# A transformer stage's work in a new order on all engines, and no unread identity products in the rotary attention

## The chip, the cores and the metric

The kernel runs on one Trainium2 chip, one program on all 8 cores. A core has TensorE (PE; its weight loads are shown as PEld), VectorE (DVE), ScalarE (ACT), GpSimd (POOL) and a sync engine (SP) that issues DMAs here. Each engine takes its instructions strictly in program order and waits on semaphores. The metric is device microseconds of the slowest core; lower is better.

## The reference, cut to what matters

The whole network is a chain of eight blocks, each added to the running `x` (2 x 1024 tokens, 128 features) after a layer norm. Every core computes the whole of one batch element up to the last attention. The change touches the second and fourth block (one transformer of two layers, called twice with the same weights) and the fifth (rotary attention).

```python
x = x + mamba(_layernorm(x))
x = x + L0_ffn(_layernorm(x), ...)      # the transformer, first call
x = x + L0_attn_b(_layernorm(x), ...)
x = x + L0_ffn(_layernorm(x), ...)      # the transformer, second call
x = x + L1_attn_a(_layernorm(x), ...)   # rotary attention, 16 heads of 8
...
def _layer(x, ...):                      # twice in a call; 8 heads of 64, window 64
    q, k, v = split(shift_token(x) @ wqkv)
    q = l2norm(q) * qs; k = l2norm(k) * ksc
    q, k = rotary_xpos(q, k)
    x = x + local_attention(q, k, v) @ wo
    h = layernorm(shift_token(x)) * lg + lb
    a, g = split(h @ w1 + b1)
    x = x + (a * gelu(g)) @ w2 + b2
```

## The kernel before

A call of the transformer is cut into 4 **units** `u` (2 layers x 2 groups of 512 tokens), and a unit into 4 **pairs** of heads; `n` counts the 16 pairs of a call and `c = n % 4` is the place in the unit. For each pair the work is: `project(n)` (queries and keys into PSUM banks 0 and 1, two products), ACT's copy `xs` and square `sq` of them (`evacuate`), SP's `swap(n)` (four DMAs that exchange halves of `xs` for the rotation), `norm(n)` (sums of squares on PE into banks 2 and 3), ACT's two steps of the inverse norm, DVE's `rotate_own` (from the banks), `rotate_swapped` (from the DMA's result) and `normalise`, then `scores(n)` on PE (a mask and 36 small products, also into banks 2 and 3), ACT's `exps(n)`, PE's `attend(n)`, DVE's `output(n)` (divides by the sums), PE's transpose `turn(n)` and ACT's copy of it (`turned`). As banks 2 and 3 are shared, `norm(n + 1)` waits for `exps(n)` and `scores(n + 1)` for `normalise(n + 1)`.

What is left of a unit once its four pairs are done (its **tail**) is done between the pairs of the next unit: `outer` (4 products with `wo`), `add_attention`, `centre` and `variance` (layer norm on PE), ACT's inverse deviation, DVE's `scale`, `hidden` (6 products), `gelus` (with two table loads), DVE's three `gate_hidden`, `out_` (3 products) and `add_ffn`. At `c = 3` the values of the next unit are computed (`values(u + 1, 0)` and `1`), ACT copies them to `va` and SP's `shift_values` copies `va` to `vs`, shifted by half a window; `attend` of the next unit reads both.

Nothing plans this at run time: each engine's order is a loop over `n` written out by hand, and each must agree with the others and with `pieces`, which deals out the two pairs of PSUM banks (4 and 5, 6 and 7) in turn. In the loop before, on PE: `turn(n)` is the last step of its own pair, so the next `scores` is behind it; `hidden` lies at `c = 1`, `centre` at the end of `c = 0`, and the two halves of `outer` around `norm` at `c = 0`. A product with 512 fp32 columns is two passes in the profile (`x2`).

The rotary attention (`Rope`) projects, splits queries and keys into bf16 parts, stores them to DRAM and loads them back in another layout. PE then computes 44 products `row(r)`, each reduced to a maximum by DVE; the maxima of the first 32 are transposed (`turn_maxima(0)`), copied by ACT and sent by four DMAs (L1786) into the row that `scores(0, 0)` waits for (`maxima_loaded`). The main loop over `z` and `j` follows. `warm(count, width)` (L1855) issues products into bank 6 that nothing reads: 18 of 512 columns before the rows, one of 256 columns after each of the 44 rows, and 4 of 512 columns before the main loop.

Of the kernel before, what the change touches and what calls it, by code (L numbers as in the profile page):

```python
# [23 lines left out]
GW = 512  # L24
# [26 lines left out]
HC = 3  # L51
# [34 lines left out]
def build(nc, ins, out):  # L86
    ctx = ExitStack()
    with ctx:
# [625 lines left out]

        def ahead(n):

            u, c = divmod(n, CH)
            return n % PAIRS + 2 < PAIRS and c != CH - 2 and not (u % UNITS and c == 1)

        class Transformer:  # L720
# [20 lines left out]
            def pieces(self, k):  # L741
                first, last = k * PAIRS, (k + 1) * PAIRS - 1
                u = first // CH
                yield "v", u, 0
                yield "v", u, 1
                for n in range(first, last + 1):
                    u, c = divmod(n, CH)
                    tail, more = u % UNITS > 0, c == CH - 1 and n < last
                    if tail and c == 0:
                        yield "wo", u - 1, 0  # L750
                    if more:
                        yield "v", u + 1, 0
                    yield "o", n, 0
                    if tail and c == 0:
                        yield "mean", u - 1, 0
                    if tail and c == 1:
                        yield "hid", u - 1, 0
                        yield "hid", u - 1, 1
                    if tail and c == 2:
                        yield "out", u - 1, 0  # L760
                    if more:
                        yield "v", u + 1, 1
                    yield "turn", n, 0
# [33 lines left out]
            def sp(self, sp, k):  # L797
# [51 lines left out]
            def pe(self, pe, k):  # L849
# [18 lines left out]
                def project(n):  # L868
                    u, c = divmod(n, CH)
                    pe.wait_ge(self.shifted, 2 * u + 2)  # L870
                    need(pe, self.rot_done, 3 * n - 2)
                    if c == 3:
                        need(pe, self.u_done, HC * u if u % UNITS else 0)
# [78 lines left out]
                def hidden(u, i):  # L952
                    if i == 2:
                        b = self.PROJ
                        pe.wait_ge(self.rot_done, 3 * min(CH * u + CH + 2, (k + 1) * PAIRS - 1) + 1)
                    else:
                        b = take("hid", u, i)
# [24 lines left out]
                for n in range(first, last + 1):  # L982
                    u, c = divmod(n, CH)
                    tail, more = u % UNITS > 0, c == CH - 1 and n < last
                    scores(n)
                    late = more or tail and c == CH - 2
                    if tail and c == 0:
# [3 lines left out]
                    if late:  # L991
                        project(n + 1)
                    if more:
                        values(u + 1, 0)
                    if late:
                        attend(n)
                    if n < last:
                        norm(n + 1)
                    if not late:
                        attend(n)  # L1000
                    if tail and c == 0:
                        outer(u - 1, 1)
                    if tail and c == 1:
                        for i in range(3):
                            hidden(u - 1, i)
                    if tail and c == 2:
                        out_(u - 1)
                    if more:
                        values(u + 1, 1)
# [14 lines left out]
            def act(self, a, k):  # L1024
# [63 lines left out]
                for n in range(first, last + 1):  # L1088
                    u, c = divmod(n, CH)
                    tail, more = u % UNITS > 0, c == CH - 1 and n < last  # L1090
                    exps(n)
                    if tail and c == 1:
                        inverse_deviation(u - 1)
                    if more or tail and c == CH - 2:
                        evacuate(n + 1)
                    if more:
                        values(u + 1, 0)
                    if n < last:
                        inverse_norm(n + 1)
                    if more:  # L1100
                        values(u + 1, 1)
                    if tail and c == 1:
                        gelus(u - 1)
                    if ahead(n):
                        evacuate(n + 2)
                    if tail and c == 0:
                        square_centred(u - 1)
                    turned(n)
# [5 lines left out]
            def dve(self, v, k):  # L1114
# [89 lines left out]
                normalise(first)  # L1204
                for n in range(first, last + 1):
                    u, c = divmod(n, CH)
                    tail = u % UNITS > 0
                    if n < last:
                        rotate_own(n + 1)
                    if tail and c == 1:  # L1210
                        scale(u - 1)
                    if c >= CH - 2:
                        output(n)
                    if n < last:
                        rotate_swapped(n + 1)
                        normalise(n + 1)
# [4 lines left out]
                    if tail and c == 1:  # L1221
                        for j in (2, 0, 1):
                            gate_hidden(u - 1, j)
# [489 lines left out]
        class Rope:  # L1713
# [130 lines left out]
            def pe(self, pe):  # L1844
# [19 lines left out]
                warm(18, GW)  # L1864
# [436 lines left out]
```

## Time and profile before

| | us |
|---|---|
| median of 2 runs | 1215.57 (1213.74 to 1217.39) |
| the profiled execution, its own time | 1215.21 |
| its span on the slowest core (core 1) | 1213.4 |
| spans of the 8 cores | 1204.1 to 1213.4 |
| first transformer call, first to last `exps` start | 189.87 to 397.25 |
| second transformer call, the same | 500.66 to 705.07 |
| rotary attention, first row to first score | 779.45 to 814.31 |

All rows are of core 1. Times are microseconds from the start of the span. A row of the timeline gives the start, the duration, the engine, the line, the operation, output <- input, shapes, the number of instructions merged, and in brackets the idle time of the engine just before with what ended it.

### The profile page before, as it was taken

To read this page: it belongs to the slowest core of one execution; us is meant where nothing else is said; L and a number is where in the kernel's file an instruction comes from. 1 tells how busy PE (TensorE), PEld (TensorE's weight loads), DVE (VectorE), ACT (ScalarE), POOL (GpSimd) and SP (SyncE) were. 2 spreads that over 40 slices of the span, in tenths; PEclk is the share of its full clock that TensorE was granted. 3 is DMA by queue.
4 is the path that set the end of the run, shared out by engine and by line. 5 is a ranking of instruction groups with operands and counts; after the bars stand their busy time and mean duration, and the time that the engine had idled before them with its cause. 6 is when DMAs were issued, how large, how long until landed. Compare 5 with 4: busy or idle time off the path is not lost.

```text
span 1213.4 us, 14904 instructions; the slowest of 8 cores (1204.1 to 1213.4 us)
## 1 busy us (share of the span) xinstructions
PE 991.0 (82%) x5785; PEld 495.5 (41%) x5785; DVE 610.7 (50%) x901; ACT 549.1 (45%) x745; POOL 124.8 (10%) x101
## 2 busy tenths in 40 slices
PE   5679766879788667878888767799999996599996
PEld 2336423434334223333434333362222222288885
DVE  1569745345454331444445433388888823533341
ACT  2423225555555223554555532116766782345452
POOL 1147841000000040000000003000000002100000
PEclk9879978889898978998989888899999999789999
DMA  7100023303131000322303101740000002200000
GB/s 219 55 1 1 1 95 79 75 19 84 35 77 29 1 14 9 83 57 50 83 19 88 27 9 69 130 70 1 1 1 1 1 1 79 40 1 1 1 1 8
DMA packets 19608, 48.97 MB, mean 40 GB/s; under 512 B 5209, under 2 KB 11793, under 8 KB 17681
## 3 DMA queue, kind: packets, MB, share of 16 engines
q1 hardware_dynamic: 19538, 48.01, 16.7%
q8 instruction: 47, 0.77, 0.3%
q14 instruction: 23, 0.19, 0.1%
HBM read 21.46 MB, written 1.72 MB: 19 GB/s over the span
## 4 chain that ended last, share of the span: by engine, by line
PE 59%; DVE 17%; ACT 7%; DMA 6%; issue 5%; SPq 4%; POOL 2%; POOLq 0%; DVEq 0%; ACTq 0%
PE ps L1913 5%; PE ps L1414 4%; PE ps L1883 4%; PE ps L1438 4%; PE ps L1900 4%; PE ps L961 4%; PE ps L876 3%; DMA xw<-xs 3%; PE ps L898 3%; SPq L808 3%; DVE ab L1141 2%; PE ps L885 2%; DVE ab L1138 2%; PE ps L864 2%; PE ps L1855 2%
## 5 line engine op out<-in xcount | busy, mean ns | idle before, releaser
L2040 DVE TENSOR_REDUCE ra_mx<-ps 128x1 f32<-128x512 f32 x256 | 162.1, 686 | 47.4 <-PE ps L1883 47.4
L1985 ACT ACTIVATE ra_pt<-ps 128x1024 f32<-128x1024 f32 x128 | 123.8, 1024 | 42.8 <-PE ps L1900 42.7
L1883 PE MATMUL ps<-ra_ks,ra_qs 72*128 72x512 bf16 x256 | 90.8, 386 | 8.4 <-DMA ra_ks<-parts 7.5
L1900 PE MATMUL ps<-ra_qs,ra_ks 73*128 73x512 bf16 x256 | 75.6, 380 | 4.7 <-ACT ra_pt L1985 4.5
L1130 DVE TENSOR_TENSOR ab<-ps,rot 128x1024 f32<-128x1024 f32 x32 | 39.2, 1225 | 78.1 <-ACT xs L1040 43.1
L885 PE MATMUL ps<-sq,headw 64*64 64x512 f32 x256 | 63.4, 613 | 14.4 <-ACT pt L1055 8.7
L961 PE MATMUL ps<-xcf,wl 128*128 128x512 f32 x96 | 57.9, 756 | 17.8 <-DVE otok L1158 12.1
L876 PE MATMUL ps<-hA,wl 128*128 128x512 f32 x128 | 65.0, 632 | 6.4 <-DVE nT L203 6.4
L1913 PE MATMUL ps<-ra_pt,ra_vc 128*32 128x512 f32 x512 | 68.2, 605 | 0.6 <-ACT ra_pt L1985 0.6
L1138 DVE TENSOR_TENSOR ab<-xw,rot 128x1024 f32<-128x1024 f32 x32 | 39.1, 1223 | 55.2 <-DMA xw<-xs 55.2
L1048 ACT ACTIVATE ps<-ps,cols 128x1024 f32<-128x1024 f32 x32 | 34.9, 1091 | 59.8 <-PE ps L885 59.8
L1414 PE MATMUL ps<-cm_qm,cm_kk 128*128 128x32 f32 (+7 forms) x256 | 55.7, 328 | 4.0 <-DVE cm_bm L1643 4.0
L1055 ACT ACTIVATE pt<-ps 128x1024 f32<-128x1024 f32 x32 | 32.8, 1025 | 52.5 <-PE ps L898 52.0
L1527 ACT ACTIVATE cm_pt<-ps 128x64 f32<-128x64 f32 (+3 forms) x64 | 26.3, 410 | 62.8 <-PE ps L1422 62.7
L1040 ACT ACTIVATE xs<-ps 128x1024 f32<-128x1024 f32 x32 | 32.8, 1025 | 43.1 <-PE ps L876 43.1
L1438 PE MATMUL ps<-cm_pt,cm_vc 128*128 128x32 f32 (+7 forms) x256 | 50.5, 325 | 0.0
L1883 PEld LDWEIGHTS ps<-ra_ks,ra_qs 72*128 72x128 bf16 x256 | 21.0, 97 | 71.5 <-DVE ra_mx L2040 36.0
L1414 PEld LDWEIGHTS ps<-cm_qm,cm_kk 128*128 128x128 f32 x256 | 42.4, 196 | 11.9 <-issue 8.0
L1855 PE MATMUL ps<-ra_wo,ident 128*128 128x256 f32 (+1 forms) x132 | 47.1, 465 | 0.0
L1148 DVE SCALAR_TENSOR_TENSOR qk<-ps,ab 128x1024 f32<-128x1024 f32 x32 | 39.2, 1225 | 11.4 <-ACT ps L1050 8.4
L921 PEld LDWEIGHTS ps<-vs,pt 128*64 128x64 f32 x512 | 32.3, 137 | 30.2 <-issue 24.3
L514 ACT ACTIVATE m_ev<-ps 128x512 f32<-128x512 f32 x32 | 19.1, 598 | 55.1 <-PE ps L400 55.1
(266 smaller groups left out, 1828.1 us busy)
## 6 DMA issues: line engine op xcount, KB each, us to landing
xw<-xs SPq DMA_DIRECT2D x128, 128.0 KB, 2.3
vs<-va SPq DMA_DIRECT2D x8, 520.0 KB, 4.5
rot<-in_rot SPq DMA_DIRECT2D x2, 2048.0 KB, 16.3
wl<-in_wl SPq DMA_DIRECT2D x2, 1606.5 KB, 15.8
vs<-va SPq DMA_DIRECT2D x8, 390.0 KB, 5.9
ra_qs<-parts SPq DMA_DIRECT2D x12, 192.0 KB
parts<-ra_pc SPq DMA_DIRECT2D x6, 256.0 KB, 2.2
cm_w<-in_cm_w SPq DMA_DIRECT2D x1, 1536.0 KB, 7.0
```

Of the source, the lines that this page charges most:

```text
L876: mm = pe.matmul(bank[self.PROJ + j], wl[:, self.layer(u), w:w + P], hA[:, self.layer(u), u % NG * GW:(u % NG + 1) * GW], start=True, stop ...
L885: mm = pe.matmul(bank[self.NORM + j][r, :], headw[r, :], sq[r, j, :], start=True, stop=True)
L961: mm = pe.matmul(bank[b + x], wl[:, self.layer(u), w:w + P], xcf[:, :], start=True, stop=True)
L1138: v.tensor_tensor(ab[:, 1, :, :], xw[:, :, :], rotl[l][:, 1, :, g * GW:(g + 1) * GW], ALU.mult)\
L1414: mm = pe.matmul(bank[e % 2][:, c0:c0 + q1 - q0], self.kk[:, n % 2, h, j * P:(j + 1) * P], self.qm[:, n % 2, h, q0:q1], start=h == 0, stop ...
L1438: mm = pe.matmul(bank[4 + u % 2][:, self.head_cols(h, q0 - base, q1 - base)], self.vc[:, n % 2, j, h, :], self.pt[:, e % 3, h * self.qw:h ...
L1855: pe.matmul(bank[6][:, 0:width], ident[:, :], self.wo[:, :, :].rearrange("p u f -> p (u f)")[:, 0:width], start=True, stop=True)
L1883: pe.matmul(bank[b], self.qs[0:self.TERMS, u, h, q0:q0 + P], self.ks[0:self.TERMS, u, h, a * GW:(a + 1) * GW], start=True, stop=True)\
L1900: mm = pe.matmul(bank[h], self.ks[0:self.TERMS + 1, u, h, j * P:(j + 1) * P], self.qs[0:self.TERMS + 1, u, h, half * GW:(half + 1) * GW], ...
L1913: mm = pe.matmul(bank[6][32 * h:32 * h + 32, :], self.vc[:, u, j, h, :], self.pt[:, e % 4, h % 2, :], start=j == 0, stop=j == TB - 1, skip ...
L1985: a.activation(self.pt[:, e % 4, :, :], ps[:, 2 * pair:2 * pair + 2, :], ACT.Exp, scale=float(RD) ** -0.5)\
L2040: v.tensor_reduce(self.mx2[:, z % 2, k:k + 1], bank[self.at("row", r)], AX_X, ALU.max).then_inc(self.max_done, 1)
```

## The change

The order of the two transformer calls is changed on every engine. `turn(n - 1)` and its copy now come right after `scores(n)` and `exps(n)`, one pair later than before. `centre` moves to `c = 1`, `hidden` with the gelus and gates to `c = 2`, both halves of `outer` to the end of `c = 0`, `out_` to the end of `c = 2`. A pair `c = 3` that is not the call's last (`near`) runs its own order: project, attend, values, norm, project, values. `project(n + 2)` is now also done ahead at `c = 1` of units with a tail. DVE puts `output(n)` behind `normalise(n + 1)` except in a `near` pair and does `rotate_own` a pair earlier. SP issues both swaps of a `near` pair ahead of `shift_values`; ACT copies the second half of the values after the second `evacuate`. No computation of the transformer is added or left out. In the rotary attention all `warm` products are gone. The parts of the diff that bear on the order (those of `pieces` and of the bank waits follow from it):

```diff
+        def near(n):
+            return n % CH == CH - 1 and (n + 1) % PAIRS > 0
         def ahead(n):
-            u, c = divmod(n, CH)
-            return n % PAIRS + 2 < PAIRS and c != CH - 2 and not (u % UNITS and c == 1)
+            return n % PAIRS + 2 < PAIRS and n % CH != CH - 2
...
             def sp(self, sp, k):
-                    if c == CH - 1 and n < last or u % UNITS and c == CH - 2:
+                    if near(n):
                         swap(n + 1)
-                    if c == CH - 1 and n < last:
-                        shift_values(u + 1)
                     if ahead(n):
                         swap(n + 2)
+                    if near(n):
+                        shift_values(u + 1)
...
             def pe(self, pe, k):
                     scores(n)
-                    late = more or tail and c == CH - 2
-                    if tail and c == 0:
-                        outer(u - 1, 0)
+                    if n > first:
+                        turn(n - 1)
+                    if tail and c == 1:
+                        centre(u - 1)
+                    if tail and c == 2:
+                        for i in range(3):
+                            hidden(u - 1, i)
+                    if near(n):
+                        project(n + 1)
+                        attend(n)
+                        values(u + 1, 0)
+                        norm(n + 1)
+                        project(n + 2)
+                        values(u + 1, 1)
+                        continue
+                    if n < last:
+                        norm(n + 1)
                     if tail and c == 1:
                         variance(u - 1)
...
+                    attend(n)
                     if ahead(n):
                         project(n + 2)
                     if tail and c == 0:
-                        centre(u - 1)
-                    turn(n)
+                        outer(u - 1, 0)
+                        outer(u - 1, 1)
+                    if tail and c == 2:
+                        out_(u - 1)
+                turn(last)
...
             def dve(self, v, k):
+                rotate_own(first + 1)
                 for n in range(first, last + 1):
-                    if n < last:
+                    if near(n):
                         rotate_own(n + 1)
-                    if tail and c == 1:
-                        scale(u - 1)
-                    if c >= CH - 2:
                         output(n)
+                    if tail and c == 2:
+                        for j in (2, 0, 1):
+                            gate_hidden(u - 1, j)
                     if n < last:
                         rotate_swapped(n + 1)
+                        if tail and c == 1:
+                            scale(u - 1)
                         normalise(n + 1)
-                    if c < CH - 2:
+                    if not near(n):
                         output(n)
+                    if n + 2 <= last and c != CH - 2:
+                        rotate_own(n + 2)
                     if tail and c == 0:
                         add_attention(u - 1)
...
         class Rope:
-                def warm(count, width):
-                    for _ in range(count):
-                        pe.matmul(bank[6][:, 0:width], ident[:, :], self.wo[:, :, :].rearrange("p u f -> p (u f)")[:, 0:width],
-                                  start=True, stop=True)
...
-                warm(18, GW)
...
                     row(r)
-                    warm(1, GW // 2)
...
-                warm(4, GW)
```

## Rows read from the trace of the kernel before

**Rows 1.** Busy time per stretch (clock, DMA share last): the rotary main loop
```profile
815.00:1023.00 208.00, 194.70 (x1025) 56.32 (x1023) 145.26 (x240) 142.41 (x165) 6.96 (x8) 1.00 0.03 8
```

**Rows 2.** Timeline of ACT, `exps` at the ends of units, both calls
```profile
189.87 1.03 ACT L1055 ACTIVATE pt<-ps 128x1024 f32<-128x1024 f32 x1 [3.43 <-PE ps L898]
...
236.51 1.03 ACT L1055 ACTIVATE pt<-ps 128x1024 f32<-128x1024 f32 x1
...
281.85 1.02 ACT L1055 ACTIVATE pt<-ps 128x1024 f32<-128x1024 f32 x1 [3.05 <-PE ps L898]
...
294.52 1.02 ACT L1055 ACTIVATE pt<-ps 128x1024 f32<-128x1024 f32 x1
...
397.25 1.03 ACT L1055 ACTIVATE pt<-ps 128x1024 f32<-128x1024 f32 x1 [3.03 <-PE ps L898]
...
500.66 1.02 ACT L1055 ACTIVATE pt<-ps 128x1024 f32<-128x1024 f32 x1 [1.16 <-PE ps L898]
...
705.07 1.02 ACT L1055 ACTIVATE pt<-ps 128x1024 f32<-128x1024 f32 x1 [3.04 <-PE ps L898]
```

**Rows 3.** Timeline, one pair without a tail (unit 0 of the first call)
```profile
201.10 1.03 ACT L1055 ACTIVATE pt<-ps 128x1024 f32<-128x1024 f32 x1 [0.90 <-PE ps L898]
202.27 1.93 PE L885 MATMUL ps<-sq,headw 64*64 64x512 f32 x8 [1.25 <-ACT pt L1055]
...
206.49 1.23 DVE L1148 SCALAR_TENSOR_TENSOR qk<-ps,ab 128x1024 f32<-128x1024 f32 x1 [1.32 <-ACT ps L1050]
...
208.69 0.63 PE L930 MATMUL ps<-ident,otok 128*128 128x128 f32 x4 [1.50 <-DVE otok L1158]
...
209.16 0.59 PE L893 MATMUL ps<-maskb,identb 128*128 128x512 bf16 x2
...
210.85 1.02 ACT L1055 ACTIVATE pt<-ps 128x1024 f32<-128x1024 f32 x1 [0.90 <-PE ps L898]
```

**Rows 4.** Timeline, steps of a tail: `outer`, layer norm, rotation, gates
```profile
254.49 0.69 ACT L1069 ACTIVATE sqf<-ps,cols 128x512 f32<-128x512 f32 x1
...
257.06 1.22 DVE L1138 TENSOR_TENSOR ab<-xw,rot 128x1024 f32<-128x1024 f32 x1
...
259.64 1.23 DVE L1148 SCALAR_TENSOR_TENSOR qk<-ps,ab 128x1024 f32<-128x1024 f32 x1
...
267.20 1.41 DVE L1183 SCALAR_TENSOR_TENSOR uh<-ps,wl,gl 128x512 f32<-128x512 f32 x2 [0.57 <-PE ps L961]
...
401.12 3.60 PE L938 MATMUL ps<-oT,wl 128*128 128x512 f32 x8
```

**Rows 5.** Timeline, the shifted values of unit 1 and the steps after
```profile
233.56 0.50 SPq L814 DMA_DIRECT2D vs<-va  x1
...
240.72 0.24 PE L921 MATMUL ps<-vs,pt 128*64 128x65 f32 x1 [0.52 <-DMA vs<-va]
...
241.81 1.98 PE L938 MATMUL ps<-oT,wl 128*128 128x512 f32 x4
```

**Rows 6.** Busy time per stretch, an idle PE and the stretch after
```profile
245.60:248.60 3.00, 0.00 (x0) 0.00 (x0) 2.90 (x6) 1.88 (x2) 0.00 (x0) 1.00 0.30 67
248.70:252.00 3.30, 3.29 (x8) 1.68 (x8) 1.22 (x1) 0.92 (x2) 0.00 (x0) 0.50 0.44 97
```

**Rows 7.** Timeline, rotary attention from the first row to the first score
```profile
779.45 0.59 PE L1883 MATMUL ps<-ra_ks,ra_qs 72*128 72x512 bf16 x1 [7.54 <-DMA ra_ks<-parts]
...
784.96 18.30 DVE L2040 TENSOR_REDUCE ra_mx<-ps 128x1 f32<-128x512 f32 x28 [0.35 <-PE ps L1883]
...
806.05 2.54 SPq L1786 DMA_DIRECT2D ra_qs<-ra_mt  x4
...
814.31 0.60 PE L1900 MATMUL ps<-ra_qs,ra_ks 73*128 73x512 bf16 x2
```

**Rows 8.** Busy time per stretch, around the transfer of the maxima
```profile
800.00:807.00 7.00, 7.00 (x34) 4.88 (x33) 6.92 (x13) 0.27 (x1) 0.00 (x0) 1.00 0.61 118
...
810.00:811.50 1.50, 1.50 (x7) 1.04 (x6) 1.33 (x3) 0.00 (x0) 0.00 (x0) 1.00 0.00 0
```

More of the change, by code:

```diff
@@ L747, in pieces @@
                     u, c = divmod(n, CH)
-                    tail, more = u % UNITS > 0, c == CH - 1 and n < last
+                    tail = u % UNITS > 0
+                    if n > first:
+                        yield "turn", n - 1, 0
+                    if tail and c == 1:
+                        yield "mean", u - 1, 0
+                    if tail and c == 2:
+                        yield "hid", u - 1, 0
+                        yield "hid", u - 1, 1
+                    yield "o", n, 0
+                    if near(n):
+                        yield "v", u + 1, 0
+                        yield "v", u + 1, 1
                     if tail and c == 0:
                         yield "wo", u - 1, 0
-                    if more:
-                        yield "v", u + 1, 0
-                    yield "o", n, 0
-                    if tail and c == 0:
-                        yield "mean", u - 1, 0
-                    if tail and c == 1:
-                        yield "hid", u - 1, 0
-                        yield "hid", u - 1, 1
                     if tail and c == 2:
                         yield "out", u - 1, 0
-                    if more:
-                        yield "v", u + 1, 1
-                    yield "turn", n, 0
+                yield "turn", last, 0
                 u = last // CH
@@ L871, in project @@
                     need(pe, self.rot_done, 3 * n - 2)
-                    if c == 3:
-                        need(pe, self.u_done, HC * u if u % UNITS else 0)
+                    if c == 0 and n % PAIRS and (u - 1) % UNITS:
+                        pe.wait_ge(self.u_done, HC * (u - 1))
                     for j in range(2):
@@ L983, in pe @@
                     u, c = divmod(n, CH)
-                    tail, more = u % UNITS > 0, c == CH - 1 and n < last
+                    tail = u % UNITS > 0
                     scores(n)
-                    late = more or tail and c == CH - 2
-                    if tail and c == 0:
-                        outer(u - 1, 0)
+                    if n > first:
+                        turn(n - 1)
[14 more added lines that the diff above has]
+                        norm(n + 1)
                     if tail and c == 1:
                         variance(u - 1)
[L991 to L996, printed above, removed]
-                    if n < last:
[L998 to L1009, printed above, removed]
+                    attend(n)
                     if ahead(n):
@@ L1089, in act @@
                     u, c = divmod(n, CH)
-                    tail, more = u % UNITS > 0, c == CH - 1 and n < last
+                    tail = u % UNITS > 0
                     exps(n)
+                    if n > first:
+                        turned(n - 1)
+                    if tail and c == 1:
+                        square_centred(u - 1)
+                    if tail and c == 2:
+                        gelus(u - 1)
+                    if near(n):
+                        evacuate(n + 1)
+                        values(u + 1, 0)
+                        inverse_norm(n + 1)
+                        evacuate(n + 2)
+                        values(u + 1, 1)
+                        continue
+                    if n < last:
+                        inverse_norm(n + 1)
                     if tail and c == 1:
                         inverse_deviation(u - 1)
[L1094 to L1103, printed above, removed]
                     if ahead(n):
                         evacuate(n + 2)
-                    if tail and c == 0:
-                        square_centred(u - 1)
-                    turned(n)
+                turned(last)
                 u = last // CH
@@ L1207, in dve @@
                     tail = u % UNITS > 0
-                    if n < last:
+                    if near(n):
                         rotate_own(n + 1)
-                    if tail and c == 1:
-                        scale(u - 1)
-                    if c >= CH - 2:
                         output(n)
+                    if tail and c == 2:
+                        for j in (2, 0, 1):
+                            gate_hidden(u - 1, j)
                     if n < last:
                         rotate_swapped(n + 1)
+                        if tail and c == 1:
+                            scale(u - 1)
                         normalise(n + 1)
-                    if c < CH - 2:
+                    if not near(n):
                         output(n)
+                    if n + 2 <= last and c != CH - 2:
+                        rotate_own(n + 2)
                     if tail and c == 0:
                         add_attention(u - 1)
-                    if tail and c == 1:
-                        for j in (2, 0, 1):
-                            gate_hidden(u - 1, j)
                     if tail and c == 2:
```

2 lines of the change are left out of this document (1 added, 1 removed).

## The prediction

> **What bounds the kernel now.** I first read the busy time per stretch. No engine fills a transformer call; the rotary main loop is a different case, with PE busy in 194.7 of 208 us at full clock [rows 1]. So I took the timeline of each engine and measured a call by its `exps`: the first call needs 207.4 us from the first to the last, the second 204.4 [rows 2]. Unit 0 takes 46.6 us, unit 1 58.0, units 2 and 3 up to the last `exps` 102.7, and a pair `c = 3` in between 12.7.
>
> In a pair without a tail the bound is a chain through all engines, because `norm(n + 1)` and `scores(n + 1)` use the banks that `exps(n)` and `normalise(n + 1)` hold [rows 3]: `exps` to `norm` 1.17 us, `norm` to `normalise` 4.22, `normalise` itself 1.23, the mask to the next `exps` 1.69. That makes 8.3 us, yet the period is 9.75. The reader should find the rest between 207.72, the end of `normalise`, and 209.16, the mask: PE stands at `turn(n)`, which waits 1.50 us for DVE's `output(n)`. Pairs with a tail are bound by the same chain with the tail's steps put into it in series. In the rotary attention PE waits 7.54 us for the load of `ra_ks`, then 35 us pass from the first row to the first score [rows 7].
>
> **The change, part by part.** I count from the start of the mask of a pair to that of the next, at full clock. Passes of 512 fp32 columns cost 3.60 / 8 = 0.45 us [rows 4].
>
> *Pair without a tail.* `turn(n - 1)` has its input long before and lies in PE's wait for `exps(n)`. It costs nothing as long as that wait (1.25 us [rows 3]) is longer than its 0.47. `output` is behind `normalise`, off the chain. With 0.05 us from `normalise` to the mask, estimated, the period is 1.17 + 4.22 + 1.28 + 1.69 = 8.4; I take 8.5, since the swapped halves now arrive just about when they are needed. Next late is the chain itself.
>
> *Near pair, `c = 3`.* `project(n + 1)` waits for `add_ffn`, which DVE now begins after `output` (the 0.97 us from the end of `normalise` to `turn` [rows 3]) and not before it. 12.67 + 0.97 = 13.65. Where there is no tail the project only has `turn` ahead of it, +0.47: 13.1.
>
> *`c = 0`.* Here the change adds a wait that I count against it. ACT copies the second half of the values behind a second `evacuate` (two activations of 1.0 us), and SP issues four swaps ahead of `shift_values`. Counted from its own mask, the shift is issued 2.5 us later than before. Before, 7.16 us passed from its first issue (233.56) to the `attend` that waited for it (240.72), which was 5.9 us after the mask, and that wait was only 0.52 us, as half of `outer` filled the time [rows 5]. Now `attend` starts at 5.9 + 2.5 = 8.4, and PE, done with `norm` at 4.8, stands for 3.6 us. Queued behind the waiting `attend` on PE are `project(n + 2)` and all of `outer`; DVE's `output`, `rotate_own` and `add_attention` wait for these. So 8.4 + 1.1 (`attend`, 240.72 to 241.81 [rows 5]) + 1.8 (`project`, 4 passes) + 3.6 (`outer`, 8 passes) = 15.0. Unit 2 needs no third part of the shift, so I take 14.3.
>
> *`c = 1`.* Scores 1.7, `turn` 0.47 and `centre` 0.9 end at 3.05; `norm` starts there, and ACT's inverse norm ends 4.2 later, at 7.25. Only then does ACT take the inverse deviation; from its first step to DVE's next rotation it is 254.49 to 257.06 = 2.57 [rows 4]. DVE runs `scale` ahead of `normalise`, which is thus late: 9.8. The next mask is at 11.1.
>
> *`c = 2`.* `hidden` has moved here: 2.15 + 12 x 0.45 = 7.5 on PE. Then gates 1.41 plus 0.15 for the wait, 9.1, then `rotate_swapped` to `normalise` 259.64 - 257.06 = 2.58, 11.7, mask at 13.0. PE itself is ready after `norm`, `attend` and `out_` (6 passes) at 13.2. I take 13.1.
>
> A full unit with a tail is 15.0 + 11.1 + 13.1 + 13.65 = 52.8 against 58.0, at full clock throughout. That is not what will be granted.
>
> *The clock.* Before, PE idle from 245.6 to 248.6 was followed by a stretch at 0.50 (1.2 GHz) in which 3.3 us of busy PE did half the work: 1.65 us lost [rows 6]. Such losses are inside the 58.0 but not inside my 52.8. The idle 3.6 us of `c = 0` is longer than the row's and sits ahead of work that PE bounds; I charge 2.2 (one loss and a third, as a fall may outlast the next stretch). The idle 2.3 us at the end of `c = 1`, ahead of `hidden`, is shorter: 1.0. Bounds for both together are 0 and 5. Unit 0 ends `c = 2` with such a gap too: 1.2.
>
> *Sum of a call.* The first pair of the first call took 201.10 - 189.87 = 11.2, less the 1.4 of the turn: 9.8. Unit 0 is 9.8 + 8.5 + 8.5 + 13.1 + 1.2 = 41.1, gain 5.5. Unit 1 is 52.8 + 3.2 = 56.0, gain 2.0. Units 2 and 3 are 52.1 + 39.2 + 6.2 = 97.5, gain 5.2. Call one gains 12.7. In call two the first pair isn't slow, so it needs 1.4 less, but it starts from 204.4: gain 11.2. What follows the last `exps` keeps its order of waits: nothing. Together 23.9 us.
>
> *The 18 wide `warm` products.* They lie ahead of the 7.54 us wait for a DMA [rows 7], which doesn't look at PE: nothing, either way.
>
> *The 44 narrow and 4 wide ones.* Before, 28 reductions took 18.30 us, 0.65 each, the pace of PE, and the first four rows were slower. Without the fill DVE sets the pace, at most 0.65, so the maxima should be issued some 3 us before 806.05. The DMA engines were 0.61 busy from 800 to 807 with loads issued long before, and idle from 810 [rows 8]. Whether the maxima pass these loads no row shows. The bounds for the first score are 807 (issue alone decides) and 810 (the loads do), against 814.31: a gain of 4.3 to 7.3. I take 809, so 5.3, nearer to the loads. Against that, PE is now idle for most of each row, so the main loop, which PE bounds [rows 1], will start at 1.2 GHz: one to two stretches like that of rows 6, 1.65 to 3.3; I take 2.5. Net 2.8, bounds 1.0 and 5.6.
>
> The page "DMA: Bandwidth & Descriptors" of the Trainium skill (Queues, rings and completion order) says that each DMA engine consumes the descriptors of a ring in order; by that the maxima wait for the loads, the first score is at 810, and the sum would be 1190. The page "TensorE: Matmul & The Clock Gate" (HAM oscillation — how this bites in real kernels) says that waits between bursts put TensorE back to its lower rate and each burst begins cold; it speaks against removing the fill, and the stretch at 0.50 agrees.
>
> **Sum.** 23.9 + 2.8 = 26.7. The profiled execution took 1215.2 against a median of 1215.6, so it stands for the runs: 1215.2 - 26.7 = 1188.5, forecast 1189.
>
> **The rivals.**
>
> *The clock is held.* If the gaps of `c = 0` and `c = 1` don't bring it down, 6 x 3.2 + 2 x 1.2 = 21.6 us come on top: 1167. For it: units are denser. Against it: rows 6 show a fall after a shorter gap than 3.6 us. Chance 0.15.
>
> *The gaps take more.* Losses at the bound of 5 per unit instead of 3.2, and a fall in pairs that I took as safe, two more per unit of 1.65: 6 x 1.8 + up to 8 x 1.65 = 11 to 24, giving 1200 to 1213. The same page of the skill (A second HAM failure mode) has short, frequent idle times between groups make the clock oscillate; by it the time would be this one. Against it, PE idled 1.25 and 1.50 us within 9.75 [rows 3] and the four transposes after still took 0.63, full rate. Chance 0.2, with small waits that my hand count missed.
>
> *The transformer gains nothing and only the fill counts.* If the moved steps cost what the chain gives back, 1215.2 - 2.8 = 1212. Chance 0.06.
>
> *Slower: the shifted values.* Place: `attend` at `c = 0`, six times. Its data come 7.16 us after the first issue now [rows 5]; with swaps in flight ahead of them, they may take longer, and PE has nothing else to do. From 4.4 us more the gain is gone (26.7 / 6); were the transfer twice as long, 6 x 7.2 = 43, giving 1232, and over 2% slower from 8.5 us more each, 1240. For it: transfers share the DMA engines. Against it: these swaps are nearly landed by then. Chance 0.04 for over 2% slower.
>
> **How the numbers follow.** My own case has 0.55, with 1180 to 1199 as its own range. About 2% (24 us, 1191.3) is what a measurement of this kernel can tell from no change, and my case straddles that: 0.37 of its 0.55 below. With the held clock 0.15, faster by over 2% is 0.52; slower 0.04; the rest, 0.44, within. The range, 1166 to 1210, reaches to the held clock and into the denser falls.
>
> **What would show it.** `exps` starts 8.4 to 8.6 us apart in unit 0; `turn` directly after `scores` with no wait for `otok`; `attend` at `c = 0` waiting some 3.5 us for `vs<-va`; pairs of about 15, 11, 13 and 13.7 us with two stretches at 0.50 per unit; the first rotary score 4 to 7 us sooner after the first row, with the main loop's first products slow. I am wrong if `c = 0` doesn't wait, if `c = 1` is nearer 16 than 11, or if the clock doesn't fall.

## The result and the profile after

| | before | after |
|---|---|---|
| median of the runs, us | 1215.45 (1212.24 to 1283.96, 10 runs) | 1198.66 (1185.71 to 1222.01, 11 runs) |
| the profiled execution, its own time | 1215.21 | 1185.71 |
| its spans, slowest core and range | 1213.4 (from 1204.1) | 1183.9 (from 1174.0) |

The ratio after to before is 0.9826, 95% interval 0.9789 to 0.9863: faster by 1.7%. The interval, 1.4% to 2.1%, leaves open whether it is the 2% at which the prediction drew its line. The ratios and the spans compared below leave out executions and cores that a disturbance on the chip, which any kernel meets, slowed at a lower granted clock; here they leave eight of the 11 runs after, median 1193.3 us, and eight of the ten before, median 1214.45 us.

I cut both traces at the same events and took the mean of the 8 cores:

| stage, us | before | after | difference |
|---|---|---|---|
| first call, first to last `exps` | 204.8 | 189.0 | -15.8 |
| second call, the same | 206.0 | 190.9 | -15.1 |
| first rotary row to first score | 34.7 | 30.9 (26.5 to 33.7) | -3.8 |
| rotary main loop, first to last score | 190.9 on each core | 197.5 (194.5 to 202.2) | +6.6 |

Rows of after are of core 0, the slowest. Lines moved: `exps` is L1058, `rows` L1884, the first score L1901. ACT's timeline, `exps` that begin a unit or end a call, answering to [rows 2]:

```profile
195.83 1.02 ACT L1058 ACTIVATE pt<-ps 128x1024 f32<-128x1024 f32 x1 [1.17 <-PE ps L902]
...
236.56 1.02 ACT L1058 ACTIVATE pt<-ps 128x1024 f32<-128x1024 f32 x1 [0.94 <-PE ps L902]
...
290.49 1.02 ACT L1058 ACTIVATE pt<-ps 128x1024 f32<-128x1024 f32 x1 [0.97 <-PE ps L902]
...
382.69 1.02 ACT L1058 ACTIVATE pt<-ps 128x1024 f32<-128x1024 f32 x1 [3.16 <-PE ps L902]
```

Unit 0 takes 40.7 us, unit 1 53.9, and units 2 and 3 up to the last `exps` 92.2. Period by period from `exps` to `exps` the call is 8.4, 8.5, 10.5, 13.3; then 16.6, 11.0, 12.9, 13.4; 14.4, 11.0, 12.9, 13.4; 16.6, 11.0, 12.9.

In the mean over the 8 cores and both calls, the pairs `c = 0` to `3` of a unit with a tail took 16.9, 15.3, 12.7 and 12.7 us before and take 16.6, 11.0, 13.0 and 13.4 now. So the gain in these units is all at `c = 1`, the pair that `hidden` has left; unit 0 gives another 4.1 us per call. No run moves `hidden` alone: that its move makes the gain at `c = 1` is argued, not shown.

A pair without a tail, the timeline answering to [rows 3]:

```profile
204.05 0.66 PE L934 MATMUL ps<-ident,otok 128*128 128x128 f32 x4
204.20 1.02 ACT L1058 ACTIVATE pt<-ps 128x1024 f32<-128x1024 f32 x1 [0.29 <-PE ps L902]
...
205.37 1.94 PE L889 MATMUL ps<-sq,headw 64*64 64x512 f32 x8 [0.66 <-ACT pt L1058]
...
209.74 1.23 DVE L1154 SCALAR_TENSOR_TENSOR qk<-ps,ab 128x1024 f32<-128x1024 f32 x1
...
211.02 0.11 PEld L897 LDWEIGHTS ps<-maskb,identb 128*128 128x128 bf16 x2 [1.55 <-DVE qk L1154]
211.12 0.69 DVE L1164 TENSOR_TENSOR otok<-ps,rden 128x512 f32<-128x512 f32 x1
...
211.25 0.38 PE L897 MATMUL ps<-maskb,identb 128*128 128x512 bf16 x1 [0.95 <-DVE qk L1154]
```

The transpose (L934) now runs without a wait, in front of PE's 0.66 us wait for `exps`. The mask's weights load at 211.02, right after `normalise` ends at 210.97, and its products run while `output` (L1164) is still going. (One of its two products has no record here.)

`c = 0` of unit 1 in the timeline, answering to [rows 5]:

```profile
236.27 0.59 SPq L818 DMA_DIRECT2D vs<-va  x1
...
243.47 0.24 PE L925 MATMUL ps<-vs,pt 128*64 128x65 f32 x1 [3.81 <-DMA vs<-va]
...
244.85 3.32 PE L880 MATMUL ps<-hA,wl 128*128 128x512 f32 x4
...
248.00 3.60 PE L942 MATMUL ps<-oT,wl 128*128 128x512 f32 x8
...
253.17 1.02 ACT L1058 ACTIVATE pt<-ps 128x1024 f32<-128x1024 f32 x1 [3.02 <-PE ps L902]
```

The busy time per stretch, `c = 0` and then the end of `c = 1`, answering to [rows 6] (PE, PEld, DVE, ACT, POOL, granted clock, DMA share, GB/s):

```profile
239.70:243.40 3.70, 0.00 (x0) 0.00 (x0) 1.97 (x2) 2.17 (x2) 0.00 (x0) 1.00 0.60 151
244.20:247.50 3.30, 3.30 (x18) 1.70 (x14) 0.90 (x2) 0.00 (x0) 0.00 (x0) 0.50 0.02 5
247.60:251.50 3.90, 3.90 (x10) 1.66 (x10) 1.22 (x1) 1.94 (x2) 0.00 (x0) 1.00 0.29 64
...
260.50:262.60 2.10, 0.00 (x0) 0.11 (x2) 2.03 (x5) 1.92 (x2) 0.00 (x0) 1.00 0.00 0
264.60:268.20 3.60, 3.60 (x10) 1.60 (x9) 0.00 (x0) 3.57 (x6) 0.00 (x0) 1.00 0.18 40
```

The forecast wait is there, 3.81 us long, and it brings the clock to 0.50 once: `project` takes 3.32 us where 1.98 is its time at full clock. The 2.1 us gap at the end of `c = 1` is there as well, and `hidden` after it runs at 1.00.

The rotary attention, the timeline of PE and SP, answering to [rows 7]:

```profile
747.73 20.50 PE L1884 MATMUL ps<-ra_ks,ra_qs 72*128 72x512 bf16 x35 [23.11 <-DMA ra_ks<-parts]
769.85 2.54 SPq L1794 DMA_DIRECT2D ra_qs<-ra_mt  x4
781.43 1.01 PE L1901 MATMUL ps<-ra_qs,ra_ks 73*128 73x512 bf16 x2 [7.19 <-DMA ra_qs<-ra_mt]
787.49 1.94 PE L1914 MATMUL ps<-ra_pt,ra_vc 128*32 128x512 f32 x8
```

The busy time per stretch there, answering to [rows 1, 8]:

```profile
747.70:768.50 20.80, 20.50 (x35) 3.62 (x35) 20.08 (x35) 0.00 (x0) 0.00 (x0) 0.50 0.79 98
774.00:781.00 7.00, 0.24 (x1) 0.00 (x0) 1.37 (x3) 0.00 (x0) 0.00 (x0) 0.50 0.35 63
782.00:800.00 18.00, 18.00 (x54) 4.30 (x51) 9.30 (x14) 8.18 (x8) 0.00 (x0) 0.50 0.00 0
801.00:819.00 18.00, 17.56 (x99) 5.03 (x98) 15.37 (x27) 12.39 (x14) 0.00 (x0) 1.00 0.01 2
```

The maxima are issued 22.1 us after the first row, against 26.6 before. The new thing is the third stretch: PE is busy in all 18 us and does 54 products, in the next 18 us it does 99. The loop starts at 1.2 GHz and stays there for 19 us.

### The profile page after: what moved, and what is told of

The parts are those of the page before. It is cut to its first block and busy times, and to the rows that moved or that the text cites. A ratio compares the mean times of both kernels' runs of the same rounds, so it can differ in the third digit from the quotient of the medians.

```text
span 1183.9 us, 14599 instructions; the slowest of 8 cores (1174.0 to 1183.9 us)
## 1 busy us (share of the span) xinstructions
PE 958.0 (81%) x5612; PEld 467.0 (39%) x5653; DVE 606.1 (51%) x901; ACT 544.2 (46%) x745; POOL 125.0 (11%) x101
## 5 line engine op out<-in xcount | busy, mean ns | idle before, releaser
L1884 PE MATMUL ps<-ra_ks,ra_qs 72*128 72x512 bf16 x256 | 102.1, 436 | 24.7 <-DMA ra_ks<-parts 23.1
L1901 PE MATMUL ps<-ra_qs,ra_ks 73*128 73x512 bf16 x256 | 79.3, 396 | 11.8 <-DMA ra_qs<-ra_mt 7.2
L880 PE MATMUL ps<-hA,wl 128*128 128x512 f32 x128 | 73.6, 703 | 6.7 <-DVE nT L203 6.4
L1914 PE MATMUL ps<-ra_pt,ra_vc 128*32 128x512 f32 x512 | 70.8, 626 | 0.6 <-ACT ra_pt L1984 0.6
L1884 PEld LDWEIGHTS ps<-ra_ks,ra_qs 72*128 72x128 bf16 x256 | 21.7, 100 | 109.4 <-DVE ra_mx L2039 54.0
L1058 ACT ACTIVATE pt<-ps 128x1024 f32<-128x1024 f32 x32 | 32.8, 1024 | 66.7 <-PE ps L902 66.7
L925 PE MATMUL ps<-vs,pt 128*64 128x65 f32 x512 | 39.1, 233 | 22.9 <-DMA vs<-va 21.7
L925 PEld LDWEIGHTS ps<-vs,pt 128*64 128x64 f32 x512 | 34.7, 146 | 48.1 <-issue 48.1
L965 PE MATMUL ps<-xcf,wl 128*128 128x512 f32 x96 | 46.1, 633 | 5.7 <-DVE xcf L1183 5.7
L1154 DVE SCALAR_TENSOR_TENSOR qk<-ps,ab 128x1024 f32<-128x1024 f32 x32 | 39.1, 1223 | 16.4 <-ACT ps L1053 15.3
L1422 PEld LDWEIGHTS ps<-cm_qm,cm_kk 128*128 128x128 f32 x256 | 42.0, 194 | 11.9 <-issue 8.0
```

The lines of the kernel that those rows point to most:

```text
L925: mm = pe.matmul(bank[b + h][w * HALF:(w + 1) * HALF, t * (DH + 1):(t + 1) * (DH + 1)], pt[:, h, t * P + w * HALF:t * P + (w + 1) * HALF], ...
L965: mm = pe.matmul(bank[b + x], wl[:, self.layer(u), w:w + P], xcf[:, :], start=True, stop=True)
L1422: mm = pe.matmul(bank[e % 2][:, c0:c0 + q1 - q0], self.kk[:, n % 2, h, j * P:(j + 1) * P], self.qm[:, n % 2, h, q0:q1], start=h == 0, stop ...
L1884: pe.matmul(bank[b], self.qs[0:self.TERMS, u, h, q0:q0 + P], self.ks[0:self.TERMS, u, h, a * GW:(a + 1) * GW], start=True, stop=True)\
L1901: mm = pe.matmul(bank[h], self.ks[0:self.TERMS + 1, u, h, j * P:(j + 1) * P], self.qs[0:self.TERMS + 1, u, h, half * GW:(half + 1) * GW], ...
L1914: mm = pe.matmul(bank[6][32 * h:32 * h + 32, :], self.vc[:, u, j, h, :], self.pt[:, e % 4, h % 2, :], start=j == 0, stop=j == TB - 1, skip ...
```

## The experiments

"Fill" is short for the three groups of unread products. Every ratio is to executions of the kernel before that were made beside the run.

### order_only and no_fill_only: the two halves of the change

`order_only` is the changed kernel with all the fill; `no_fill_only` is the kernel before without it, that is, with this edit:

```diff
-                warm(18, GW)
...
                     row(r)
-                    warm(1, GW // 2)
...
-                warm(4, GW)
```

> The new order with all the unread products of the rotary attention kept. If the order alone is worth what the two calls' spans show (15.8 and 15.1 us on the mean of the cores) and dropping the fill costs time, this runs at 1215.4 - 31 = 1184 to 1185 us, ahead of the changed kernel's median, its rotary main loop takes 190.9 us on every core, and its runs lie within some 5 us of each other. If the rival holds, that dropping the fill is worth a few us and the spread of the changed kernel comes from the new order, this runs at 1199 to 1204 us with the same spread of 15 us.

> The old order, without the unread products. If the main loop starts at 1.2 GHz and stays there for 8 to 24 us of full work, as in the changed kernel, its profile shows about +3 us between the first row of the rotary attention and the loop's end, and the timed runs are 5 to 20 us slower than before, spread over more than 10 us: 1220 to 1235. If the rival holds, that the fill only held up the first score, it is 3 to 8 us faster: 1207 to 1212.

`order_only`: median 1224.83 us (1197.2 to 1239.88, 7 runs), no ratio, so the 1184 to 1185 us of the expectation were neither met nor refuted. Its undisturbed cores (0, 1, 4, 5) have spans of 1171.8 to 1180.2 us, in the mean 1176.6 against 1207.1 for the same cores before and 1180.4 after. Their calls take 187.9 to 194.4 and 190.0 to 192.4 us, row to score 34.1 to 35.4, the loop 190.9. `no_fill_only`: median 1237.68 us (1220.88 to 1313.08, 12 runs), ratio 1.0072 (1.0016 to 1.0128): slower, by less than 2%. Its calls are as before, row to score is 28.1 to 32.0, and the loop 194.4 to 202.3. Busy time per stretch of its core 5, after the first score and later:

```profile
808.00:826.00 18.00, 18.00 (x54) 4.44 (x53) 9.30 (x14) 8.01 (x8) 0.00 (x0) 0.50 0.00 0
833.00:851.00 18.00, 17.55 (x97) 5.09 (x90) 15.01 (x25) 11.99 (x16) 0.00 (x0) 1.00 0.00 1
```

So the new order makes all of the gain, and taking the fill out costs time in either order, by the same slow stretch.

### turn_only: the moved transpose by itself

```diff
                     scores(n)
+                    if n > first:
+                        turn(n - 1)
...
-                    turn(n)
+                turn(last)
```

> The old order and the fill, with one step moved: the transpose of a pair and its copy come after the scores of the next pair. If the gain of the new order in pairs without a tail is the 1.4 us for which the mask stood behind the transpose, pairs of unit 0 take 8.4 us instead of 9.75 and the kernel gains 5 to 12 us: 1204 to 1210. If the rival holds, that the order of hidden and outer products matters more, the pairs with a tail stay at 17, 15.7, 12.7 and 12.7 us and the gain is below 5 us.

Median 1220.57 us (1211.37 to 1271.12, 12 runs), ratio 0.9964 (0.9909 to 1.002): no difference. The calls take 204.9 and 206.7 us in the mean, as before. ACT's timeline of its core 0, unit 0:

```profile
198.68 1.02 ACT L1059 ACTIVATE pt<-ps 128x1024 f32<-128x1024 f32 x1 [0.29 <-PE ps L900]
207.22 1.02 ACT L1059 ACTIVATE pt<-ps 128x1024 f32<-128x1024 f32 x1 [0.46 <-PE ps L900]
219.17 1.02 ACT L1059 ACTIVATE pt<-ps 128x1024 f32<-128x1024 f32 x1 [6.61 <-PE ps L900]
```

The period is the new one, 8.5 us, where pairs have no tail. At the end of the unit and in tails nothing is left of it: core 3 has 12.0 and 14.3, then 16.5, 15.6, 13.1, 13.1, where it had 12.0 and 14.2, then 16.9, 15.7, 12.7, 12.7 before. The rival of the expectation held. The gain needs steps of the tail moved too.

### outer_first_fill and shift_first_fill: the wait at c = 0, cured in two ways

`outer_first_fill` is the changed kernel with the fill and `outer` ahead of `attend` (DVE's `add_attention` and `pieces` follow); `shift_first_fill` has the fill and, in a near pair, the order of before for the shift (SP shown; PE's and ACT's second half of the values follow):

```diff
+                    if tail and c == 0:
+                        outer(u - 1, 0)
+                        outer(u - 1, 1)
                     attend(n)
                     if ahead(n):
                         project(n + 2)
-                    if tail and c == 0:
-                        outer(u - 1, 0)
-                        outer(u - 1, 1)
...
                     if near(n):
                         swap(n + 1)
+                        shift_values(u + 1)
                     if ahead(n):
                         swap(n + 2)
-                    if near(n):
-                        shift_values(u + 1)
```

> The new order and the fill, with both halves of the outer projection ahead of the attend that waits for the shifted values at c = 0, and DVE's addition ahead of the output. If PE's idle time there is all the wait for the shifted values, the 3.6 us of outer fill it: pairs at c = 0 fall from 14.4 to 16.6 us to 11 to 12, the clock doesn't fall there, and the kernel gains 6 x 3.6 to 6 x 5.2 us more: 1153 to 1163. If the rival holds, that something else is as late (the copy of the transposes, the rotated halves), c = 0 stays above 14 us and the time near 1180.

> The new order and all the fill, but in a near pair the second half of the values is computed and copied ahead of the second projection, and its shift issued ahead of the second swap, as before. If attend at c = 0 waits for the shifted values alone, the wait falls by 2 to 2.5 us: pairs at c = 0 take 12 to 14 us instead of 14.4 to 16.6, and a call 186 us or less instead of 190. If the rival holds, that the swap then lands late behind the shift and takes the wait's place, c = 0 stays at 14 to 17 us.

`outer_first_fill`: median 1175.76 us (1158.95 to 1257.6, 6 runs), ratio 0.9547 (0.942 to 0.9674), calls of 176 to 180 us, `c = 0` at 11.6 to 12.0. `shift_first_fill`: median 1192.54 (1163.94 to 1206.95, 5 runs), no ratio; on undisturbed cores spans of 1154.6 to 1163.5, calls of 179.6 to 183, `c = 0` at 11.8 to 12.6 and `c = 1` at 11.8 to 13.4, up from 11.0. PE's timeline at `c = 0`, unit 1, core 0, of `outer_first_rows`, which has the same order (below):

```profile
235.56 3.70 PE L942 MATMUL ps<-oT,wl 128*128 128x512 f32 x8
...
239.49 0.24 PE L925 MATMUL ps<-vs,pt 128*64 128x65 f32 x1 [0.23 <-DMA vs<-va]
...
240.57 1.99 PE L880 MATMUL ps<-hA,wl 128*128 128x512 f32 x4
```

The same of `shift_first_fill`:

```profile
238.36 0.24 PE L924 MATMUL ps<-vs,pt 128*64 128x65 f32 x1 [1.39 <-DMA vs<-va]
...
239.44 1.98 PE L879 MATMUL ps<-hA,wl 128*128 128x512 f32 x4
241.26 3.60 PE L941 MATMUL ps<-oT,wl 128*128 128x512 f32 x8
```

In both the wait shrinks and `project` runs at its full rate, 1.98 us. The wait and the clock that it costs are together worth some 4 us per unit with a tail (a call of 189 us becomes one of 177, three such units). Filling it with `outer` is the better cure: `c = 1` stays at 10.8 to 11.9.

The clock still falls, in another place. Busy time per stretch of core 3 of `outer_first_rows`, the end of `c = 1` in unit 1 and the start of `c = 2`:

```profile
256.00:257.80 1.80, 0.00 (x0) 0.00 (x0) 1.76 (x4) 1.80 (x2) 0.00 (x0) 1.00 0.00 0
258.80:262.10 3.30, 3.30 (x38) 2.66 (x31) 1.01 (x1) 1.87 (x3) 0.00 (x0) 0.50 0.52 116
```

Over its 8 cores, 27 of the 48 gaps of 2.0 to 2.2 us at this place are followed by a fall, 3 of 48 in the changed kernel. So `c = 2` takes 13.5 us in the mean instead of 13.0.

### outer_first, outer_first_last4, outer_first_rows: which unread products count

The order of `outer_first_fill` with no fill, with only `warm(4, GW)`, and with only `warm(1, GW // 2)` after each row.

> The new order with outer ahead of attend, without any unread product in the rotary attention. If the fill matters only through the clock of the rotary main loop, the transformer calls take 177 to 180 us as with the fill, the first rotary score comes 26 to 34 us after the first row instead of 35, and the loop takes 194 to 203 us instead of 190.9: a profile 2 to 5 us above the 1160 us of the kernel with the fill, and more in some runs. If the rival holds, that the loop's slow clock depends on what the transformer did before, the loop takes 190.9 us.

> The same with only the 4 wide unread products between the rows and the main loop. If the clock rises with any 7 us of full work of 128-row fp32 products and the loop's own products are what doesn't raise it, the loop starts at full clock and takes 191 to 192 us, and the first score comes 28 to 34 us after the first row: 1 to 5 us better than with all the fill. If the rival holds, that the idle PE in the rows decides, the loop still starts slow and takes 194 to 203 us.

> The same with only the 44 narrow unread products, one behind each row. If the clock is held by the fill in the rows, all rows but the first few and the loop run at full clock: 190.9 us for the loop, the first score 31 to 33 us after the first row, as the 4 wide products (3.5 us) no longer stand ahead of it, so 1 to 4 us better than all the fill. If the rival holds, that the wait for the maxima's transfer lets the clock fall again, the loop takes 194 us or more.

| | median, us | ratio | row to score | main loop |
|---|---|---|---|---|
| `outer_first` | 1175.12 (1170.18 to 1247.33, 4 runs) | 0.9631 (0.951 to 0.9752) | 27.8 to 32.5 | 195.0 to 202.3 on undisturbed cores |
| `outer_first_last4` | 1182.0 (1153.77 to 1243.21, 6 runs) | none | 31.2 to 32.5 | 190.9 on cores 0 to 5 |
| `outer_first_rows` | 1158.83 (1154.12 to 1178.62, 5 runs) | 0.9487 (0.9369 to 0.9604) | 30.9 to 33.5 | 190.9, one core 192.4 |

The last column leaves out cores 4 and 5 of `outer_first` (215.0 and 208.9 us) and 6 and 7 of `outer_first_last4` (205.3). The rival of the first expectation failed, as did those of the other two: either group alone keeps the loop at full clock. `outer_first_rows` has the shortest median of all kernels here; that it is ahead of `outer_first_last4`, whose fastest run took 1153.77 us against 1154.12, is not shown.

### fill_last and both_rows

`both_rows` is `outer_first_rows` with the edit of `shift_first_fill`. `fill_last` is the changed kernel with one line back:

```diff
+                warm(4, GW)
```

> The changed kernel with only the 4 wide unread products back, just ahead of the rotary main loop; the 18 and the 44 stay out. Theory: the changed kernel loses in the main loop because its first products run at 1.2 GHz (194.5 to 202.2 us per core against 190.9, mean 6.6 us more), and the 4 products alone bring the clock up before the first score. Then the loop takes 190.9 us on undisturbed cores, the first row to the first score stays at 27 to 34 us (mean about 31), the calls stay at 189 and 191 us, and the time is some 6 us under that of the changed kernel: about 1192, ratio to before 0.977 to 0.98. Rival: the cold start comes from the transformer's new order and the missing 44 products together, and 4 products are too few behind it: the loop still takes 194 to 202 us and the time stays at about 1199. Third: the 4 products stand in the wait for the maxima and delay the first score by their 3.5 to 7 us; then the loop is 190.9 but the way to the first score is 34 us or more and nothing is gained.

> The best version so far (outer products ahead of attend at c = 0, 44 narrow products kept, median 1158.8) with the values and their shift moved ahead of the second project and its swaps again in the near pair. Theory (the shifted values are off the path once outer is ahead of attend): the version without this has only 0.9 us of waits for vs left in the whole run, so nothing is won at c = 0; the step project(n + 2) comes later, so c = 1 goes from 11.0 to 11.8 us six times as in the earlier run with that order, and the time is 1160 to 1165. Rival (what is left at c = 0 is still the late shift and the falls of the clock that follow it, 7 to 18 us at 1.2 GHz in a call): the c = 0 pairs go from 11.7 to about 11.0 and the stretches at half clock shrink, and the time is 1150 to 1156, ratio 0.94 to 0.945.

`fill_last`: median 1181.19 us (1179.07 to 1248.87, 7 runs), ratio 0.9716 (0.9689 to 0.9744). PE's timeline of core 0:

```profile
762.95 4.39 PE L1890 MATMUL ps<-ra_ks,ra_qs 72*128 72x512 bf16 x8 [0.33 <-DVE ra_mx L2046]
767.14 5.19 PE L1863 MATMUL ps<-ra_wo,ident 128*128 128x512 f32 x8
772.17 0.60 PE L1907 MATMUL ps<-ra_qs,ra_ks 73*128 73x512 bf16 x2
```

Busy time per stretch of the rows, the four wide products and the first 18 us of the loop:

```profile
740.80:761.80 21.00, 20.56 (x36) 3.67 (x36) 20.28 (x36) 0.00 (x0) 0.00 (x0) 0.50 0.78 108
767.20:772.10 4.90, 4.90 (x9) 1.96 (x8) 1.27 (x3) 0.00 (x0) 0.00 (x0) 0.68 0.20 39
772.20:790.20 18.00, 18.00 (x100) 5.51 (x102) 15.83 (x28) 12.74 (x15) 0.00 (x0) 1.00 0.00 1
```

The rows run at 0.50 as in the changed kernel. Within the four wide products the clock rises, and the first score takes 0.60 us and not 1.01. The loop is 190.9 us on all 8 cores; row to score is 31.0 to 33.0, mean 32.1, 1.2 more than without them. The theory held, but the time is 11 us below the 1192 that it gave: it counted the 6.6 us of the mean core, and the slowest core gained 12.4 (below).

`both_rows`: median 1178.59 us (1166.85 to 1230.67, 6 runs), ratio 0.9662 (0.9612 to 0.9711). Cores 2 to 5 of the profiled execution have spans of 1146.5 to 1158.1 against 1143.0 to 1151.9 for the same cores of `outer_first_rows`. Their `c = 0` is 11.6 to 12.2 against 11.6 to 11.9, and `c = 1` 11.5 to 13.1 against 10.8 to 11.9. Once `outer` fills the wait, an earlier shift gains nothing and the later `project` costs a little, as the first theory had it. That rests on these four cores; the 1160 to 1165 us that the theory gave did not come.

## Why the prediction was right, and where it was not

The forecast of 1189 (2.2% faster, range 1166 to 1210) stands against 1198.66 and a ratio of 0.9826. The direction and the chain were right. Two terms were mis-sized, with opposite signs, and the step from one execution to the median failed. That the mean core gained just what was forecast is luck.

**Chain terms, right.** Plain pair 8.5 us, measured 8.4 and 8.5. Shift to `attend` 7.16 us, carried over from [rows 5], measured 243.47 - 236.27 = 7.20; the wait 3.6, measured 3.81. `c = 1` 11.1 against 11.0, `c = 2` 13.1 against 12.9, near pair 13.65 against 13.4; `c = 0` of unit 2 14.3 against 14.4 where the clock held. `outer_first_fill` and `shift_first_fill` show that the wait, with the clock that it cost, was the cause of the 16.6. Unit 0 was less exact: its first pair in the second call takes 8.4 to 10.4 us over the cores, not 8.4 throughout, and its pair `c = 2` 8.9 to 10.9 where the sum has 8.5 + 1.2.

**Clock charge in a unit, too large.** I charged 2.2 at `c = 0` and 1.0 at `c = 1`. Against my full-clock figures `c = 0` of core 0 lost 1.6, 0 and 1.6 us in the first call and 1.7, 2.8 and 2.6 in the second (16.7, 17.1, 17.6), mean 1.7. `c = 1` lost nothing, though its gap of 2.1 us is there. That is 6 x (0.5 + 1.0) = 9 us, about what the calls gained beyond the forecast (30.9 against 23.9). I had a row for a gap of 3.0 us [rows 6] and none for a shorter one, though the trace of before has it. Busy time per stretch of its core 1, the idle time ahead of `hidden` at `c = 1` and the work after:

```profile
259.80:261.70 1.90, 0.00 (x0) 0.00 (x0) 1.87 (x3) 1.61 (x3) 0.00 (x0) 1.00 0.00 0
262.40:265.70 3.30, 3.30 (x6) 1.22 (x5) 0.00 (x0) 0.63 (x1) 0.00 (x0) 0.50 0.02 5
```

So a gap of 2.0 us was followed by a fall, in 36 of 48 cases over the 8 cores. A charge of 1.0 was fair by that trace, and that it came to nothing in the changed kernel (3 of 48) no row of before could tell. Nor does a longer gap always bring a fall. The same view of the changed kernel, core 0, the wait for the shifted values in unit 2:

```profile
293.60:296.80 3.20, 0.00 (x0) 0.01 (x1) 1.71 (x2) 2.18 (x2) 0.00 (x0) 1.00 0.48 133
297.00:303.00 6.00, 6.00 (x44) 3.12 (x42) 2.04 (x4) 1.94 (x2) 0.00 (x0) 1.00 0.15 35
```

The length of a gap alone does not decide; what else does, no run shows.

**The 18 wide products, right.** PE now waits 23.11 us where it waited 7.54, and the way from the last `exps` to the first row is 71.2 us in the mean, 72.6 before.

**First score, a little too large.** Taken 5.3 us sooner, bounds 4.3 to 7.3; measured 3.8 in the mean, below the lower bound, and from 1.0 on core 0 to 8.2 on core 1 against the mean before. The issue of the maxima came 4.5 us earlier, where I had some 3. What follows depends on the loads. On core 0 the DMA engines were still 0.35 busy between 774 and 781, and the maxima landed at the end of that. Busy time per stretch of core 1, where the loads were over by 768:

```profile
763.00:765.00 2.00, 1.26 (x4) 0.29 (x3) 2.00 (x4) 0.27 (x1) 0.00 (x0) 0.50 0.51 119
767.00:769.00 2.00, 2.00 (x4) 0.31 (x3) 2.00 (x4) 0.00 (x0) 0.00 (x0) 0.50 0.06 18
769.20:787.20 18.00, 18.00 (x55) 4.64 (x54) 10.46 (x16) 8.20 (x8) 0.00 (x0) 0.50 0.00 0
```

There the first score came at 769.22 with no wait at all, 4.4 us after the issue at 764.85. So the maxima do stand behind the loads when these are late. The DMA packets show it too: on core 0 the 16 packets of 256 bytes that carry the maxima, issued at 769.85, start between 779.15 and 779.91, and the last 8192-byte packet of the loads starts at 779.30; on no core does the first of the 16 start more than 1.4 us ahead of that last one. The statement from "DMA: Bandwidth & Descriptors" of the Trainium skill (Queues, rings and completion order) on which the prediction leaned, that a ring's descriptors are consumed in order, agrees with 11.6 us on core 0 against 4.4 on core 1.

**Cold start of the main loop, the term that was mis-sized most.** I took "one to two stretches like that of rows 6", 2.5 us, bounds 1.65 to 3.3. It cost 3.6 to 11.3 us, mean 6.6, above the upper bound on every core. The fall was right; its length was not. I assumed that a loop which PE bounds brings the clock back as the busy stretches of the transformer do. It did not for 8 to 24 us after the first score. With it the removal of the fill is a loss of 6.6 - 3.8 = 2.8 us per core and not a gain of 2.8. `no_fill_only` shows the loss without the new order, and `fill_last` shows the cause: four products take it away.

**Profiled execution for median, wrong for this kernel.** In the mean over all cores of the undisturbed executions the span went from 1208.5 (11 executions, those beside `fill_last`) to 1181.9 (nine, one of them beside the 11 runs). That is 26.6, the forecast's 26.7, but only because +7 and -5.6 cancel. The metric is the slowest of 8 cores, and the length of the cold start differs from core to core: the slowest is 9.9 us above the mean after, 5.3 before, and 5.4 in `fill_last`. The profiled execution after, 1185.71, was the lowest of all. In the slowest-core figure 21.9 us of the 26.6 remain.

**Rivals.** "The clock is held" was half true, at `c = 1` alone. "The gaps take more" hardly came: on core 0 every pair `c = 1`, `2` and `3` of a tail has its full-clock length, and only a few `c = 2` of other cores have 14.4 or 14.5. The slower case did not come; the transfer of the shift took the same 7.2 us.

## What to carry to other kernels

Count over all cores how often a gap of PE is followed by a fall of the clock, and keep both ends as bounds: gaps of 2.0 to 2.2 us at `c = 1` had 36 falls of 48 in one order of the steps, 3 in another and 27 in a third. Price a cold start apart for each loop: being busy did not end it soon here. Before unread products are taken out, look at what follows the last of them; here 4 of them, about 5 us in a wait for a DMA, were worth 7.9 us on the mean core (1181.9 to 1174.0) and 12.4 on the slowest (1191.8 to 1179.4); the two stages of the profiled executions account for 5.4 of the 7.9. Where the metric is the slowest of 8 cores, a step whose length varies costs its bad case, so read all the cores. An unavoidable wait for a transfer is best covered by independent work of the same engine put ahead of it: `outer` ahead of `attend` brought 26 us more per core (mean spans 1174.0 in `fill_last`, 1147.7 in `outer_first_rows`; 1147.0 in one execution of `outer_first_last4`, which keeps the same fill as `fill_last`).

## What the hardware showed that I had not expected

TensorE can stay at 1.2 GHz under full work. On core 0 of the changed kernel it was busy in 18.00 of 18 us at a granted clock of 0.50; on its 8 cores the stretch at 0.50 after the first score lasted 8 to 24 us, in the 72- and 73-row bf16 products and 32-column outputs of this loop. Afterwards the same loop ran at 1.00 by itself. The rule of "TensorE: Matmul & The Clock Gate" of the Trainium skill (Part 1: The HAM clock gate), that an array which is kept busy soon leaves its lower rate, holds for the transformer, where the stretches at 0.50 of core 0 lasted 3.4 or 6.8 us, and not for this loop; here the measurement decides. Four fp32 products of 128 rows and 512 columns (5.19 us) raised it. So did 44 narrow ones between the rows. What about them does it was not tried: the loop, too, has fp32 products of 128 rows, with 32 columns of weights where these have 128, and it, too, has no gaps. Why the stretch lasts 8 us on one core and 24 on another is open as well.
